# Side work of TensorE laid out over 40 blocks, and query products in half-row pieces

### Which function is being tuned?

```python
xn = layernorm(x)
q = einsum('bnhd,hed->bnhe', xn.reshape(B, N, 16, 16), Wq)      # 16 heads of 16
scores = einsum('bnhe,bmhe->bhnm', q, q) * 4                     # queries serve as keys and values
res = einsum('bhnm,bmhe->bnhe', softmax(scores), q)
s = res.reshape(B, N, D) @ Wp.T + bp
h = square(relu(xn @ W_fc.T))                                    # 256 -> 1024
y = h @ W_proj.T                                                 # 1024 -> 256
spk = 5 steps of: mem = 0.9 * mem + y - (mem > 1); spk = (mem > 1)
out = x + s * silu(mean(spk over the steps))
```

### Which lines change?

The old plan gave each of four stretches of a batch a fixed number of blocks (9, 9, 13 and 9) and cut its columns over those; the query products were whole groups of 32-column strips in the third stretch. The new plan lays the four stretches end to end, 456 columns for a middle batch, and cuts them over all 40 blocks in the shares 10 (three tiles) and 16 (four tiles). The query products become pieces of 64 rows (three per half), placed among the second layer's pieces in stretches two and four, all through bank 0. Layer norm of the next batch, its split, spikes, tanh and combine get other places in the orders of VectorE, GpSimd and ScalarE. The row sums stay a strip group. The diff's description also names the square's high part taken from the bank; the kernel before already computes it so, and the diff leaves that line as it is.

```diff
-SHARE = [3, 4, 3, 3, 3]
+SHARE = [10, 16, 10, 10, 10]
-BANK = {... Q: [0, 2, 1, 0], C: [0]}
+BANK = {... Q: [0, 0, 0, 0], C: [0]}
-PIECES = {FC: 6, Y: 48, PROJ: 12}
-COLUMNS = {FC: 2, Y: 1, PROJ: 1}
-PLAIN = [(XT, 2, 0, 0), (XT, 3, 1, 0), (Q, 0, 1, -1), (Q, 1, 3, -1), (Q, 2, 5, -1), (Q, 3, 7, -1)]
-ROW_SUMS_AT = 24
+PIECES = {FC: 6, Y: 48, PROJ: 12, Q: 3}
+COLUMNS = {FC: 2, Y: 1, PROJ: 1, Q: 2}
+UNHALVED = {FC: AHEAD, Y: 0, PROJ: 0, Q: KD * NH}
+STRIPS = [(C, 0, 3, -58)]
...
-def stretches(first, last):
-
-    return (0, 4, 16, 29, 40) if first else (0, 9, 18, 27, 36) if last else (0, 9, 18, 31, 40)
...
+    def layers(own, other, then, queries):
+
+        return [((0, Y, own), 16), ((1, Q, queries), 3), ((0, Y, own), 12), ((1, Q, queries + 1), 3), ((0, Y, own), 20)] + then + [((0, Y, other), 48)]
+
+    early = [whole(0, FC, *range(1, KF)) + whole(-1, PROJ, 2, 3), whole(0, FC, *range(KF)) + whole(-1, PROJ, 2)]
...
+    second = [layers(0, 1, whole(0, FC, 8), 0),
+              (whole(0, FC, 7) if first else whole(-1, PROJ, 3)) + [((0, Y, 1), 10), ((1, Q, 0), 3), ((0, Y, 1), 12), ((1, Q, 1), 3), ((0, Y, 1), 26), ((0, Y, 0), 48)]]
+    third = [whole(0, FC, *range(9, 16)) + whole(0, PROJ, 0, 1), whole(0, FC, *range(8, 16)) + whole(0, PROJ, 0)]
+    fourth = [layers(2, 3, [(None, 6)] if last else whole(1, FC, 0), 2), whole(0, PROJ, 1) + [((0, Y, 3), 10), ((1, Q, 2), 3), ((0, Y, 3), 12), ((1, Q, 3), 3), ((0, Y, 3), 26), ((0, Y, 2), 48)]]
...
+    slots = len(TURNS) - 4 if last else len(TURNS)
+    share = [SHARE[i % len(BLOCKS)] for i in range(slots)]
+    cuts = [even(begins[-1] * sum(share[:i]) / sum(share)) for i in range(slots + 1)]
+    return sorted(pieces), begins, cuts
...
-            early = at < begin + even(0.6 * (upto - begin))
+        early = at < cuts[slot] + even(0.62 * (cuts[slot + 1] - cuts[slot]))
...
+                    if kind == Q:
+                        chunk = k % 2
+                        if begins and i == 0:
+                            pe.wait_ge(s.xt_in[k], b * 32)
+                        return nc.tensor.matmul(bank[:, :], w_q16[here, x, chunk, :],
+                                                xn_t16[parity][here, y, chunk, half * HALF:(half + 1) * HALF],
+                                                start=begins and i == 0, stop=ends and i == 2)
...
-                    if kind == Q:
-                        chunk, half = k % 2, k // 2
-                        pe.wait_ge(s.xt_in[k], b * 32)
-                        for n, (x, y) in enumerate(TERMS):
-                            for strip in range(G):
-                                own = slice(STRIP * strip, STRIP * strip + STRIP)
-                                ins = nc.tensor.matmul(bank[own, :], w_q16[:, x, chunk, own],
-                                                       xn_t16[parity][:, y, chunk, half * HALF:(half + 1) * HALF],
-                                                       start=n == 0, stop=n == 2)
...
-                    tasks = [(0, 30), (1, 35)]
+                    tasks = [(0, 26), (1, 35)]
...
-                        (27.5, spikes, (b, 0, (0, 1))), (28.3, spikes, (b, 0, (2, 3, 4))), (31.7, gate, (b, 0)),
...
+                        (21.5, spikes, (b, 0, (0, 1))), (23.5, spikes, (b, 0, (2, 3, 4))), (28.6, gate, (b, 0)),
...
-                        (stats_at, stats_by), (apply_at, apply_by) = ((0.6, 0.3), (3.0, 0.3)) if first else ((4.0, 0.5), (8.6, 0.4))
+                        (stats_at, stats_by), (apply_at, apply_by) = ((0.6, 0.3), (3.0, 0.3)) if first else ((3.6, 0.35), (6.9, 0.3))
...
-                            tasks += [((3.5 if first else 9.5) + (0.6 if first else 0.8) * i, split_x, (b + 1, i)) for i in range(4)]
+                            tasks += [(at, split_x, (b + 1, i)) for i, at in enumerate((3.6, 4.3, 5.0, 5.7) if first else (7.4, 8.1, 11.3, 12.0))]
```

More of the change, by code:

```diff
@@ L100 @@
 TAIL = [(PROJ, k) for k in range(2, 4)]
-BANK = {FC: [k % KF % 3 for k in range(16)], Y: [1, 2, 1, 2], PROJ: [2, 0, 2, 0], XT: [0, 0, 2, 0], Q: [0, 2, 1, 0], C: [0]}
+BANK = {FC: [k % KF % 3 for k in range(16)], Y: [1, 2, 1, 2], PROJ: [2, 0, 2, 0], XT: [0, 0, 2, 0], Q: [0, 0, 0, 0], C: [0]}
 TERMS = ((0, 0), (0, 1), (1, 0))
-PIECES = {FC: 6, Y: 48, PROJ: 12}
-COLUMNS = {FC: 2, Y: 1, PROJ: 1}
-PLAIN = [(XT, 2, 0, 0), (XT, 3, 1, 0), (Q, 0, 1, -1), (Q, 1, 3, -1), (Q, 2, 5, -1), (Q, 3, 7, -1)]
-ROW_SUMS_AT = 24
+PIECES = {FC: 6, Y: 48, PROJ: 12, Q: 3}
+COLUMNS = {FC: 2, Y: 1, PROJ: 1, Q: 2}
+UNHALVED = {FC: AHEAD, Y: 0, PROJ: 0, Q: KD * NH}
+STRIPS = [(C, 0, 3, -58)]
 def prep_groups(exact):
@@ L126, in bank_of, with row_streams, whole @@
     return (k + 2) % 3 if first and kind == FC and k < KF else BANK[kind][k]
-def stretches(first, last):
-    return (0, 4, 16, 29, 40) if first else (0, 9, 18, 27, 36) if last else (0, 9, 18, 31, 40)
[L134 to L139, removed]
-    if first:
[L141 to L145, removed]
+def row_streams(first, last):
+    def whole(offset, kind, *numbers):
+        return [((offset, kind, k), PIECES[kind]) for k in numbers]
+    def layers(own, other, then, queries):
+        return [((0, Y, own), 16), ((1, Q, queries), 3), ((0, Y, own), 12), ((1, Q, queries + 1), 3), ((0, Y, own), 20)] + then + [((0, Y, other), 48)]
+    early = [whole(0, FC, *range(1, KF)) + whole(-1, PROJ, 2, 3), whole(0, FC, *range(KF)) + whole(-1, PROJ, 2)]
+    if first:
+        early = [whole(0, FC, *range(AHEAD, KF)), [(None, 6)] + whole(0, FC, *range(AHEAD, KF - 1))]
+    second = [layers(0, 1, whole(0, FC, 8), 0),
+              (whole(0, FC, 7) if first else whole(-1, PROJ, 3)) + [((0, Y, 1), 10), ((1, Q, 0), 3), ((0, Y, 1), 12), ((1, Q, 1), 3), ((0, Y, 1), 26), ((0, Y, 0), 48)]]
+    third = [whole(0, FC, *range(9, 16)) + whole(0, PROJ, 0, 1), whole(0, FC, *range(8, 16)) + whole(0, PROJ, 0)]
+    fourth = [layers(2, 3, [(None, 6)] if last else whole(1, FC, 0), 2), whole(0, PROJ, 1) + [((0, Y, 3), 10), ((1, Q, 2), 3), ((0, Y, 3), 12), ((1, Q, 3), 3), ((0, Y, 3), 26), ((0, Y, 2), 48)]]
+    return [[[item for item in row if not (last and item[0] and item[0][1] == Q)] for row in pair] for pair in (early, second, third, fourth)]
@@ L148, in even, with laid_out @@
 def even(columns):
     return 2 * round(columns / 2)
[L153 to L163, removed]
+def laid_out(first, last):
+    pieces, begins, done = [], [0], {}
+    for pair in row_streams(first, last):
+        for rows, items in enumerate(pair):
+            at = begins[-1]
+            for group, count in items:
+                for _ in range(count):
+                    if group is not None:
+                        i = done.get((rows, group), 0)
+                        done[rows, group] = i + 1
+                        pieces.append((at, rows, group, i))
+                    at += COLUMNS[group[1] if group is not None else FC]
+        begins.append(at)
+    slots = len(TURNS) - 4 if last else len(TURNS)
+    share = [SHARE[i % len(BLOCKS)] for i in range(slots)]
+    cuts = [even(begins[-1] * sum(share[:i]) / sum(share)) for i in range(slots + 1)]
+    return sorted(pieces), begins, cuts
@@ L166, in plan, with turn_at @@
+def turn_at(cuts, at):
+    slot = max(i for i in range(len(cuts) - 1) if cuts[i] <= at)
+    return slot, (at - cuts[slot]) / (cuts[slot + 1] - cuts[slot])
 def plan(first, last, exact):
     slots, plain, ends = [[] for _ in TURNS], [[] for _ in TURNS], {}
[L170 to L191, removed]
-            early = at < begin + even(0.6 * (upto - begin))
[L193 to L203, removed]
-        whole = []
[L205 to L211, removed]
@@ new lines, in plan @@
+    pieces, begins, cuts = laid_out(first, last)
+    opened = {}
+    for at, rows, group, i in pieces:
+        kind = group[1]
+        slot, within = turn_at(cuts, at)
+        early = at < cuts[slot] + even(0.62 * (cuts[slot + 1] - cuts[slot]))
+        begun = rows if group != (0, FC, 0) else 1 - rows
+        later = opened.setdefault(group, begun) != rows
+        if not exact:
+            slots[slot].append(group + (rows, i, not later, later, early))
+        elif i == PIECES[kind] - 1 and later:
+            slots[slot].append(group + (None, 0, True, True, early))
+        if i == PIECES[kind] - 1 and later:
+            ends[group] = slot + 0.45 + 0.5 * within
@@ L212, in plan @@
+    if not last:
+        whole = []
+        for kind, k, n, at in STRIPS:
+            turns = [i for i in range(len(TURNS)) if (cuts[i] >= begins[n] + at if at > 0 else cuts[i] <= begins[n] - at)]
+            whole.append((kind, k, turns[0] if at > 0 else turns[-1]))
         for kind, k, slot in whole:
-            if exact or kind != XT:
+            if not (exact and kind == C):
                 plain[slot].append((1, kind, k))
                 ends[(1, kind, k)] = slot + 0.3
+        if exact:
+            for k in range(KD * NH):
+                slot = (5 if first else 9) + k // 2 * 3
+                slots[slot].append((1, XT, k, None, 0, True, True, False))
```

(57 more changed lines are left out.)

### What did one profiled run look like?

How to read it: one execution, slowest core, us unless ns; L and a number is a source line. 1 busy time by engine, 2 the same in 40 slices (tenths; PEclk the granted TensorE clock), 3 DMA queues, 4 the chain that set the end, 5 groups by cost and what they waited for, 6 DMA issues and landing times.

```text
span 2453.7 us, 68950 instructions
## 1 busy us (share of the span) xinstructions
PE 2348.7 (96%) x25920; PEld 993.2 (40%) x25920; DVE 1456.3 (59%) x2444; ACT 1987.3 (81%) x2123; POOL 850.3 (35%) x801
## 2 busy tenths in 40 slices
PE   5999999999999999999999999999999999999996
PEld 2334344443444434344343444434444343443433
DVE  6356565675655756566675655656456665666663
ACT  3778888888888888888888888888888888888875
POOL 5224324243232433324343232432324343243420
PEclk8999999999999999999999999999999999999998
DMA  4112131130312213131130311213122121311200
GB/s 136 38 41 70 32 106 36 49 76 24 100 36 67 58 42 82 36 94 48 36 80 27 106 36 53 71 32 92 36 75 58 40 76 36 106 36 41 84 19 28
DMA packets 128474, 143.51 MB, mean 58 GB/s; under 512 B 81937, under 2 KB 84242, under 8 KB 125714
## 3 DMA queue, kind: packets, MB, share of 16 engines
q1 hardware_dynamic: 127858, 138.61, 21.0%
q10 hardware_dynamic: 288, 0.39, 0.1%
HBM read 89.11 MB, written 34.08 MB: 50 GB/s over the span
## 4 chain that ended last, share of the span: by engine, by line
PE 86%; ACT 7%; issue 3%; DVE 2%; DMA 1%; POOL 0%; SPq 0%; ACTq 0%; DVEq 0%; POOLq 0%
PE acc L721 39%; PE scores L748 20%; PE aux L620 14%; PE aux L611 8%; ACT e L925 7%; PE aux L626 2%; PE aux L695 2%; DMA q_scratch<-q_lo 0%; DVE x_tok L965 0%; DMA const<-consts 0%; PE aux L676 0%; DMA c_scratch<-c_row 0%; POOL q_store L1286 0%; PE aux L702 0%; DVE q_hi L978 0%
## 5 line engine op out<-in xcount | busy, mean ns | idle before, releaser
L925 ACT ACTIVATE e<-scores 128x1024 f32<-128x1024 f32 x2048 | 1945.6, 1026 | 415.5 <-PE scores L748 413.3
L721 PE MATMUL acc<-e,v_ones 128*32 128x512 f32 (+1 forms) x10240 | 1015.3, 514 | 4.6 <-DVE acc_t L1063 3.0
L748 PE MATMUL scores<-query_stack,key_stack 49*128 49x512 f16 x4096 | 687.5, 383 | 56.2 <-ACT e L925 43.8
L1311 POOL TENSOR_TENSOR r_squared<-r 128x512 f32<-128x512 f32 x256 | 268.1, 1047 | 665.4 <-DVE r L1032 647.2
L721 PEld LDWEIGHTS acc<-e,v_ones 128*32 128x32 f32 x10240 | 268.3, 109 | 468.4 <-issue 376.6
L611 PE MATMUL aux<-xn_t,w_fc 64*128 64x512 f16 x3024 | 438.9, 378 | 1.8 <-DVE y_sb L1013 1.8
L620 PE MATMUL aux<-w_proj,h_t 64*128 64x256 f16 x6144 | 436.0, 269 | 3.1 <-POOL h_t L1314 3.1
L748 PEld LDWEIGHTS scores<-query_stack,key_stack 49*128 49x128 f16 x4096 | 164.6, 94 | 617.3 <-ACT e L925 479.8
L620 PEld LDWEIGHTS aux<-w_proj,h_t 64*128 64x128 f16 x6144 | 333.5, 94 | 99.9 <-POOL h_t L1314 3.4
L1314 POOL TENSOR_TENSOR h_t<-r_squared,h_t 128x512 f16<-128x512 f32 x256 | 308.9, 1207 | 36.7
L1063 DVE STREAM_TRANSPOSE acc_t<-acc 128x512 f32<-128x512 f32 x128 | 91.4, 714 | 291.4 <-PE acc L721 290.3
(11 more groups left out here) (78 smaller groups left out, 1007.3 us busy)
## 6 DMA issues: line engine op xcount, KB each, us to landing
key_stack<-q_scratch SPq DMA_DIRECT2D x381, 64.0 KB
query_stack<-q_scratch SPq DMA_DIRECT2D x381, 64.0 KB
x_tok<-x SPq DMA_DIRECT2D x16, 1024.0 KB, 4.9
x_out<-x SPq DMA_DIRECT2D x32, 512.0 KB, 4.0
out<-x_out SPq DMA_DIRECT2D x31, 512.0 KB, 3.3
q_scratch<-q_hi SPq DMA_DIRECT2D x32, 256.0 KB
q_scratch<-q_lo SPq DMA_DIRECT2D x32, 256.0 KB
query_stack<-c_scratch SPq DMA_DIRECT2D x128, 4.0 KB
```

Source lines behind the costliest of these rows:

```text
L721: ins = nc.tensor.matmul(acc[STRIP * n:STRIP * (n + 1), cols], v_ones[:, j, G * g + n, :], e[:, tile, n % 2, cols], start=j == 0 and low = ...
L748: return nc.tensor.matmul(bank, key_stack[base:base + 49, at, j * P:(j + 1) * P], query_stack[base:base + 49, at, half * HALF:(half + 1) * ...
L925: nc.scalar.activation(e[:, tile % NE, :, :], scores[tile % 2][:, :, :], ACT.Exp, scale=4.0 if exact else SCORE_SCALE).then_inc(s.exp_done, 1)
L1311: nc.gpsimd.tensor_tensor(r_squared[:, :], tile, tile, ALU.mult).then_inc(s.rsq_set, 1)
```

### How long did it take before?

| what | value |
|---|---|
| time, median of 3 runs | 2452.0 us (2451.93 to 2453.22) |
| the profiled execution | 2455.6 us, span 2453.7 us |
| TensorE matmuls busy | 2348.7 us, 96% |
| ScalarE busy | 1987.3 us, 81% |
| VectorE busy | 1456.3 us, 59% |
| GpSimd busy | 850.3 us, 35% |
| chain that ended last | TensorE 86%, ScalarE 7%, issue 3%, VectorE 2% |
| TensorE idle before score tiles | 56.2 us, of which 43.8 us ended by an exponential |
| exponential of one tile | 2048 times, 1026 ns in the mean |
| mean granted TensorE clock | 0.992 of full speed |

### What did the forecast say?

TensorE, busy for 96% of the span, was taken as the bound. Savings of 77 us in 14 middle batches and some 5 us in the first and last, less 10 us for new waits, gave 2380 us, range 2358 to 2415 us.

### What happened to the run time?

Run time went up by 8.1%.

The kernel after takes 2649.8 us (median of 4 runs) against 2452.0 us: a ratio of 1.081, 95% interval 1.079 to 1.083. It is slower by 198 us; the forecast was 2380 us.

A forecast was written before the change was run, and what follows sets the result against it.

The forecast's parts named there:

- the way to a slower end: Next batch's start: late query product delays stores and stack loads for first scores; 8 us per batch gives about 2490 us; slower 0.07.
- 10 us for all waits: Whole kernel: 10 us taken off the saving for new waits from later query products, square, row sums and bank 0.
- The forecast gain of 5.5 us per batch: Middle batches: 148.6 us falls to 143.1 us, saving 5.5 us in each of 14, 77 us together.
- 143.1 us forecast: A middle batch under the new plan: 141.8 us of blocks, 0.9 us for 8 more columns, 0.4 us for row sums.
- the sum 32 x 3.28 + 8 x 4.60: TensorE's 40 blocks per batch: 32 of three tiles with 10 columns, 8 of four with 16, 141.8 us.
- 0.4 us had been allowed: Row sums in each batch: 0.4 us added to the block times.
- TensorE bounds the kernel: Where the change acts: TensorE sets the time, busy 96% of the span, with 86% of the chain of waits.
- a block of three does not get shorter below about 10 columns: Three-tile blocks: the third score tile waits for the first exponential; 6 columns still took 3.26 us.
- the query pieces in half-row form: Query products: the pieces cost the same columns as the old strips, so they only move.
- the first batch became shorter by 4.3 us, though the last became 5.5 us longer: First and last batches: some 5 us saved there.
- The old plan's third stretch really lost time: Blocks 18 to 30: every second or third underfull with 6 columns, about 0.4 us lost in each, query strips on top.

### Why was the prediction wrong?

**The main cause: the load of the next batch's x came about 15 us later, VectorE and TensorE stood still for it, and TensorE's clock fell.** A batch runs in 40 blocks, each of three or four score tiles with its sums and side pieces. The change puts the last query product at block 33, where it had been at block 29. SyncE's queue then stores the queries, loads the query and key stacks group by group, and only behind the last group issues the load of the x for the batch after. The first store follows VectorE's last work on the queries by 0.35 us in both kernels. That whole run of the queue took 47.1 us before and 46.8 us after, but it starts 36.7 us ahead of the next batch before and 21.5 us ahead after. So x was issued 25.3 us into the batch instead of 10.4 us and landed at about 30 us. VectorE asks for it at about 17.5 us, takes its work in order, and waited 12.8 us per batch (179.9 us in 14 waits); behind it no bank of the first layer was emptied, and TensorE stopped for 7.4 to 13.5 us, 11.5 us on average. With the order of SyncE's queue alone changed, so that the x load goes ahead of the last two groups of stack loads, the kernel took 2464.1 us instead of 2649.8, blocks 5 and 6, at the stall, fell from 16.3 and 6.0 us to 3.71 and 4.79 us, and the mean granted clock rose from 0.960 to 0.992. Of the 14.2 us per batch by which the kernel is longer than before, 13.7 us went with that move.

**The late query products had been named as the way to a slower end, but with the wrong victim.** The prediction priced the path from the late products to the next batch's first scores (the stack stores and loads), and took off 10 us for all waits. Those scores did not wait: TensorE's waits for the stack loads sum to 3.9 us in the whole kernel, a single wait, and to 4.7 us in the kernel before. What waited was the one transfer that stands behind the stack loads in the same queue and has nothing to do with the queries. That step failed: it followed the data of the query products and not the order of the queue that carries them. Against the 10 us allowed for waits stand some 192 us in fourteen batches. The change itself shows no difference in SyncE's code.

**The size of the loss holds the clock as well.** TensorE's 14 long stops are 161 us together, 11.5 us per batch, where 13.7 us per batch went with the stall. In the one shown above VectorE's idle time is 12.76 us, and the granted clock was 0.82 in it and 0.71 over the 10 us behind it. Block 5 is longer by 12.6 us than without the stall and block 6, which has no wait for x, by 1.2 us. How the difference divides between the clock and work that was late is not measured.

**That the layer norm is earlier on VectorE is not the cause.** With the change's early places for the layer norm put into the kernel before, and nothing else, the time was 2453.9 us, ratio 1.0009 (0.9999 to 1.0018). With the old places put back into the kernel after it was 2741.7 us: the wait for x stayed at 178 us, and the transposed x came too late for the query products, another 67.7 us.

**The forecast gain of 5.5 us per batch did not come either: block times were taken as a matter of columns alone.** The prediction took 3.28 us for a block of three tiles with 10 columns and 4.60 us for a block of four with 16, from blocks of the second layer (a column is a side piece 256 wide, with its partner on the other half of the rows). Where nothing else happens this held: blocks 2, 3, 7, 13, 16 to 19 and 36 to 39 take 3.26 to 3.28 and 4.60 us. But with the stall gone a batch takes 149.1 us against 143.1 us forecast and 148.6 us before. The step that failed is the sum 32 x 3.28 + 8 x 4.60: it left out that the new cuts fall inside the groups of pieces that add up in one bank, first those of one half of the rows and then those of the other; a group of the first layer has 12 columns.

- In the old plan a first-layer group begins and ends at block borders, and the second half of the rows takes it over only after the sums and scores of the next block. In the new one it takes over in the middle of a block and must wait for the first half's last piece. Groups of the second layer and query products change halves inside blocks, too. In all, sixteen blocks are longer by 0.19 to 0.26 us each (8, 9, 28 and 29 take 3.50 to 3.54 us with 10 columns, 11, 26 and 31 take 4.79 us with 16), 3.5 us together. In the trace with the x load ahead, these sixteen blocks and blocks 1 and 21 are the ones in which a weight load waits for TensorE's own piece, in each of the 14 middle batches (279 such waits in the whole run, 89 us); the kernel before has none. In the kernel before, moving the cuts of the first stretch by two columns gave the same step, 3.48 to 3.71 us with 12 columns, and 2476.7 us, ratio 1.0101 (1.0084 to 1.0117). With the second stream of pieces two columns behind the first, the 279 waits fell to 67, of which 60 are those of the query products, and blocks 8, 24 and 28 fell from 3.49 to 3.54 us to 3.26 to 3.30 us with the same 10 columns. Block 9 stayed at 3.50 us, with 11 columns then. No run took the handover out of the four blocks of the query products.
- Blocks 1 and 21 hold two such handovers, and the bank that a group leaves is wanted again in the same block before VectorE has emptied it: 5.53 and 5.45 us instead of 4.60, 1.8 us together. The timeline of the run with the x load ahead shows that wait in block 1, two pieces from the end:

```profile
1242.27 1.92 PE L725 MATMUL acc<-e,v_ones 128*32 128x512 f32 x16
...
1245.88 0.80 PE L618 MATMUL aux<-xn_t,w_fc 64*128 64x512 f16 x4
1247.18 0.47 PE L618 MATMUL aux<-xn_t,w_fc 64*128 64x512 f16 x2 [0.49 <-DVE h_t L1044]
```

- The row sums' block takes 4.52 us, 1.0 us above a plain block with its 12 columns, where 0.4 us had been allowed: 0.63 us of it is a wait for VectorE's c_row, which stands behind the split of the attention sums, before bank 0 can take the next group.

3.5 + 1.8 + 0.6 is 5.9 us, and the forecast missed by 6.0 us.

The Trainium skill, page "TensorE: Matmul & The Clock Gate", section "Single matmul latency", gives the constant part of one matmul's latency at the full clock as 166 ns. A handover here costs 0.19 to 0.26 us, somewhat more, with a semaphore in it; no run shows the latency of a matmul by itself.

**What was right:** TensorE bounds the kernel once the stall is gone (89% of the chain of waits with the x load ahead, 86% before); a block of three does not get shorter below about 10 columns; the query pieces in half-row form found room as ordinary columns; the first batch became shorter by 4.3 us, though the last became 5.5 us longer. The old plan's third stretch really lost time (3.26 us for 6 columns, 3.91 us with a query group on top), and the new plan has no such blocks. It pays as much for that elsewhere: 149.1 us per batch without the stall against 148.6 us before.

What stays open: how much of the last batch's 5.5 us is due to which of its tasks, and whether a plan that keeps both even columns and handovers at block borders exists. That the late query products start the queue late is read from the two traces, where the first store follows VectorE's last work on the queries by 0.35 us; no run put the query products alone back to block 29.

### What carries over to other kernels?

Moving a producer later delays what stands behind its transfers in the same DMA queue, also a load that doesn't depend on it (here by 15 us): follow the queue in its order to the next load that some engine will ask for, and compare its landing with the moment of asking. An even share of work over slots is worth its sum only if the cuts don't open new dependencies inside a slot: where two halves take turns on one accumulator, a border that lies inside a slot cost 0.2 us here, and a border with sums and scores between the two halves cost nothing. An idle wait of a dozen microseconds on TensorE can cost more than its length: here 11.5 us of idle time went with a loss of 13.7 us, and the granted clock was 0.71 over the 10 us behind one such wait.

### What did the runs show of the hardware that I had not expected?

A piece of one half of the rows that waits for the last piece of the other half leaves the weight load idle for 0.34 us and the block 0.19 to 0.26 us longer, although both run on the same engine in program order. The trace names the place by itself, as a wait of a weight load for TensorE's own piece. And the granted clock stayed low behind the stall: 0.82 over VectorE's wait of 12.76 us, and 0.71 over the 10 us that followed, in which TensorE worked again after an idle time of 11.39 us.
